# A two-layer transformer kernel: weight loads moved to ScalarE's queue, finish and kept rows spread anew, rank product one step later, first attention on raw transposed rows

**Trace summary.** The page is one execution under the profiler, slowest core; times in us unless marked ns, Lnnn a source line. Parts: engine busy times, 40 slices in busy tenths (PEclk is TensorE's granted clock), DMA queues, the critical chain, the costliest instruction groups (busy, mean ns, idle before and its releaser), DMA issues.

```text
span 1434.8 us, 28298 instructions
## 1 busy us (share of the span) xinstructions
PE 1257.9 (88%) x9316; PEld 783.9 (55%) x9316; DVE 872.1 (61%) x3100; ACT 837.9 (58%) x1593; POOL 596.5 (42%) x775
## 2 busy tenths in 40 slices
PE   3878799999999999999999999999888887988791
PEld 1323355555555555555555556555555555978791
DVE  4464655667675766676667666665666562543384
ACT  3765676677656756675667566755533443544362
POOL 1000133343445344343534254335445455676585
PEclk8978999999999999999999999999989999999996
DMA  9042092000000000000000000000001021465662
GB/s 343 1 179 83 8 5 2 1 8 1 8 9 17 1 8 14 10 8 1 16 8 9 1 16 1 8 3 14 1 21 77 1 88 46 141 193 180 193 213 93
DMA packets 76589, 73.01 MB, mean 51 GB/s; under 512 B 42296, under 2 KB 52928, under 8 KB 76320
## 3 DMA queue, kind: packets, MB, share of 16 engines
q1 hardware_dynamic: 71904, 61.84, 18.1%
q0 software_dynamic: 4544, 9.38, 1.9%
HBM read 39.38 MB, written 31.81 MB: 50 GB/s over the span
## 4 chain that ended last, share of the span: by engine, by line
PE 56%; DVE 15%; ACT 9%; issue 9%; POOL 7%; POOLq 2%; DMA 0%; another core or an unknown queue 0%; SPq 0%; DVEq 0%
PE scores L1737 12%; PE outs L1755 9%; PE outs L1884 7%; PE work L1677 7%; PE work L1784 4%; DVE scores L1244 3%; PE scores L1871 3%; DVE ra L1237 3%; ACT a_buf L960 3%; PE scores L1706 3%; ACT ra L966 2%; POOL choice_rows L906 2%; POOL big L884 2%; PE work L1857 2%; PE work L1845 2%
## 5 line engine op out<-in xcount | busy, mean ns | idle before, releaser
L1244 DVE CUSTOM_DVE_ANT_0 scores<-scores,mask_qk 128x512 f32<-128x512 f32 (+3 forms) x512 | 238.9, 519 | 173.7 <-PE scores L1706 173.5
L954 ACT ACTIVATE big<-scores 128x1024 f32<-128x1024 f32 (+1 forms) x192 | 169.8, 885 | 231.1 <-PE scores L1737 226.8
L801 POOL TENSOR_SCALAR_AFFINE_SELECT big<-big 128x256 f32<-128x256 f32 x256 | 101.2, 408 | 468.4 <-ACT big L954 438.0
L960 ACT ACTIVATE a_buf<-scores 128x1024 f32<-128x1024 f32 x256 | 248.1, 1029 | 44.5 <-PE scores L1871 44.2
L1737 PE MATMUL scores<-ra 64*128 64x512 f32 (+3 forms) x1536 | 184.3, 345 | 13.0 <-ACT a_buf L960 4.7
L821 POOL TENSOR_TENSOR big<-big 128x768 f32<-128x768 f32 x64 | 116.6, 1822 | 133.9 <-issue 53.6
L1737 PEld LDWEIGHTS scores<-ra 64*128 64x128 f32 x1536 | 121.6, 187 | 63.6 <-issue 41.5
L1755 PE MATMUL outs<-big 128*64 128x512 f32 (+3 forms) x1024 | 154.1, 443 | 0.0
L1884 PE MATMUL outs<-a_buf 128*16 128x512 f32 x1024 | 146.8, 648 | 2.0 <-ACT a_buf L960 1.8
L1237 DVE TENSOR_TENSOR ra<-work,ra 128x512 fp32r<-128x512 f32 x128 | 88.4, 691 | 89.8 <-ACT ra L966 89.7
L1028 ACT ACTIVATE big<-scores,b_sb 128x128 f32<-128x128 f32 x312 | 88.0, 368 | 83.9 <-PE scores L1938 57.6
(11 more groups left out here) (222 smaller groups left out, 2343.1 us busy)
## 6 DMA issues: line engine op xcount, KB each, us to landing
a_buf<-in_w SPq DMA_DIRECT2D x78, 256.0 KB
sorted_rows<-xrows SPq DMA_DIRECT2D x34, 520.0 KB, 6.8
qkT<-sorted_rows SPq DMA_DIRECT2D x78, 65.0 KB
a_buf<-in_x SPq DMA_DIRECT2D x8, 256.0 KB, 2.7
x_rows<-x SPq DMA_DIRECT2D x8, 256.0 KB
a_buf<-in_w SPq DMA_DIRECT2D x1, 2048.0 KB, 8.0
ra<-x_rows SPq DMA_DIRECT2D x8, 256.0 KB
a_buf<-choice_rows SPq DMA_DIRECT2D x6, 256.0 KB, 3.7
```

Of the source, the lines that this page charges most:

```text
L954: activation(prob1(g, i), d[:, :, 0:256] if i == 2 else d, ACT.Exp, scale=SCALE1).then_inc(unit_free("pair", g, i), 1)
L960: activation(prob0(c)[:, i * 1024:(i + 1) * 1024], unit_wait(act, "cosine", c, i), ACT.Exp).then_inc(unit_free("cosine", c, i), 1)
L1244: return v.tensor_tensor_reduce(scores_, scores_, mask_qk[:, SEQ - width:SEQ], -1.0, 3e38, ALU.add, ALU.min, neg_max[:, qt, j:j + 1])
```

**Starting point.**

- time, median of 3: 1434.65 us (1430.69 to 1435.87)
- profiled execution: time, span: 1436.96 us, 1434.8 us
- TensorE busy: 1257.9 us (88%)
- VectorE busy: 872.1 us (61%)
- ScalarE busy: 837.9 us (58%)
- GpSimd busy: 596.5 us (42%)
- mean granted TensorE clock: 0.95

**Reference program.**

```python
x = x + attn0(layernorm(x))   # 16 heads of 8, l2-normed q and k, softmax, no mask
x = x + ffn0(layernorm(x))    # top 1 of 8 experts, hidden 32, gelu
x = x + attn1(layernorm(x))   # 16 heads of 64, causal softmax, output projection
x = x + ffn1(layernorm(x))    # top 2 of 8 experts, hidden 512, gelu; ends in its own
                              # layernorm: LN(x + sum of gated experts) * gamma + beta
```

**Modification.** Nine things are done at once.

- The weights of a tile are issued by ScalarE (weights_wanted), six tiles ahead, and no longer by SyncE behind the tile's rows. The first six are issued in step 6 of the last full pass.
- The finish of the first five batches starts at tile LATE.tile + 9 and every 3 tiles, where it was + 5 and every 4; the buffers of its statistics grow from two to three.
- Kept x3 rows are fetched back from tile 13 on, every third tile, where it was tile 30 on, every tile. Sorted rows of the last batch are sent one indirect store a tile, from tile 24, where it was two a tile from 25.
- The rank product (ranks1) and its copy move from step 5 to step 6.
- The first attention reads x transposed from memory (x_T0, a new input that is transposed on the host). Its weights are centred once (column means subtracted by two products with ones and one VectorE operation), and the row's inverse deviation is applied by ScalarE as it copies the projections. Standardize, four transposes and a copy per batch are gone.
- In step 5 the low part of x2 comes ahead of normalize on VectorE.
- The first tile's transposed rows are copied one step earlier on VectorE.
- Behind the loop GpSimd computes all inverse deviations ahead of its sums with x3.
- The last batch's sum with x3 runs on VectorE, and its store waits for that alone.

```diff
-AT_TABLES, AT_SEND, AT_KEPT, AT_BACK = 23, 25, 26, 30
+AT_TABLES, AT_SEND, AT_KEPT, AT_BACK = 23, 24, 22, 13
-FINISH_AT, FINISH_EVERY = LATE.tile + 5, 4
+FINISH_AT, FINISH_EVERY = LATE.tile + 9, 3
...
+    if p == 6:
+        add(t, ("rank", t))
     add(o.pair(2), ("k", o.pair(2)))
     add(o.pair(1), ("mT", o.pair(1)))
...
-        add(h, ("xT0", h))
...
-    if p == 5:
-        add(t, ("rank", t))
...
+            def next_x_T(h):
+                if h:
+                    work_wait(sp, "qkv0", h - 1, TILES - 1)
+                sp.dma_start(xT_h, x_T0[h]).then_inc(x_T_loaded, 16)
...
-                if n >= W1_RING:
-                    sp.wait_ge(hidT_full, n - W1_RING + 1)
-                cols = sp.value_load(expert_at[0:1, n:n + 1], min_val=0,
-                                     max_val=(EXPERTS - 1) * HID1)
-                sp.dma_start(w1_tile(n), w1_1[:, bass.ds(cols, HID1)]).then_inc(
-                    w1_tile_in[n % W1_RING], 16)
...
                 if n == AT_BACK:
+                    sp.wait_ge(kept, 16 * LAST_T)
+                if n == AT_BACK + 3 * LAST_T:
                     sp.wait_ge(kept, 16 * BATCH)
-                if AT_BACK <= n < AT_BACK + BATCH:
-                    sp.dma_start(x3_kept(n - AT_BACK), x3_rows[n - AT_BACK]).then_inc(x3_back, 16)
+                b, k = divmod(n - AT_BACK, 3)
+                if k == 0 and 0 <= b < BATCH:
+                    sp.dma_start(x3_kept(b), x3_rows[b]).then_inc(x3_back, 16)
...
-                if AT_SEND <= n < AT_SEND + TILES:
-                    send_rows(LAST_T, (n - AT_SEND,))
+                if AT_SEND <= n < AT_SEND + TILES * CHOICES:
+                    send_rows(LAST_T, ((n - AT_SEND) // CHOICES,), ((n - AT_SEND) % CHOICES,))
...
             for b in range(LATE.first, LATE.last):
-                inverse_deviations("fin", b, b % 2)
-                if b > LATE.first:
-                    add_x3(b - 1)
-            add_x3(LAST_T)
+                inverse_deviations("fin", b, b % 3)
+            for b in range(LATE.first, LAST_T):
+                add_x3(b)
...
             def qkv_moved(h, t):
                 w = work_wait(act, "qkv0", h, t)
-                copy(qk0(h).rearrange("p (w t n) -> p w t n", w=2, t=TILES)[:, :, t, :],
-                     w[:, 0:2 * DIM].rearrange("p (w n) -> p w n", w=2))
...
+                act.wait_ge(rstd_ready["a0"], h + 1)
+                activation(qk0(h).rearrange("p (w t n) -> p w t n", w=2, t=TILES)[:, :, t, :],
+                           w[:, 0:2 * DIM].rearrange("p (w n) -> p w n", w=2), ACT.Copy,
+                           scale=rstd[:, 1, t:t + 1])
...
+            def weights_wanted(n):
+                chunks[n] = act.value_load(chunk_at[0:1, n:n + 1], min_val=0,
+                                           max_val=(EXPERTS - 1) * CH1)
+                if n >= W1_RING:
+                    act.wait_ge(hidT_full, n - W1_RING + 1)
+                act.dma_start(w1_tile(n), w1_1[:, bass.ds(chunks[n] * P, HID1)]).then_inc(
+                    w1_tile_in[n % W1_RING], 16)
             def hidden_gelu(n):
-                chunk = act.value_load(chunk_at[0:1, n:n + 1], min_val=0,
-                                       max_val=(EXPERTS - 1) * CH1)
+                chunk = chunks.pop(n)
...
-                if (o.i, p) == (LAST_PASS, 0):
+                if (o.i, p) == (LAST_PASS - 1, 6):
                     act.wait_ge(tables_ready, 1)
+                    for n in range(W1_AHEAD):
+                        weights_wanted(n)
                 if o.pair(-1) is not None:
                     inverse_sums(o.pair(-1))
                     sums_inverted(o.pair(-1))
...
             dve.wait_ge(first_in, 16 * 2)
+            dve.wait_ge(sums_full, 1)
+            v.scalar_tensor_tensor(wqkv0_sb[:], outs[:, 0, 0:3 * DIM], -1.0 / DIM, wqkv0_sb[:],
+                                   ALU.mult, ALU.add).then_inc(weights_centred, 1)
...
+                if (o.i, p) == (LAST_PASS - 1, 7):
+                    x_T_moved(0)
                 if (o.i, p) == (LAST_PASS, 0):
-                    for n in range(3):
-                        x_T_moved(n)
+                    x_T_moved(1)
+                    x_T_moved(2)
...
-                if p == 3 and h is not None:
-                    standardize("a0", h, x_in(h), rows_h)
...
-                if p == 5 and o.pair(-1) is not None:
-                    normalize(o.pair(-1))
                 if p == 5 and f is not None:
                     w = work_wait(dve, "x2T", f)
                     dve.wait_ge(x_hi, f + 1)
                     v.tensor_tensor(x2_lo[:], w, x2_hi[:].bitcast(F32),
                                     ALU.subtract).then_inc(free_of("x2T", f), 1)
-                if p == 5 and t is not None:
+                if p == 5 and o.pair(-1) is not None:
+                    normalize(o.pair(-1))
+                if p == 6 and t is not None:
                     ranks_moved(t)
-                if p == 6 and t is not None:
                     slots1(t)
                     gates1(t)
...
-            scaled(LAST_T)
+            link(scaled(LAST_T))
+            v.tensor_tensor(chosen(LAST_T, 0), chosen(LAST_T, 0), x3_kept(LAST_T),
+                            ALU.add).then_inc(out_last, 1)
...
+            for j in range(2):
+                last = mm(outs[j * D1:(j + 1) * D1, 0, 0:3 * DIM], ones[:], wqkv0_sb[:], start=True,
+                          stop=True)
+            last.then_inc(sums_full, 1)
...
+                if p == 6 and t is not None:
+                    ranks1(t)
                 if o.pair(2) is not None:
                     project("k", 1, o.pair(2))
...
-                if p == 4 and h is not None:
-                    pe.wait_ge(rows_ready["a0"], h + 1)
-                    transposes(rows_h, "xT0", h)
...
-                if p == 5 and t is not None:
-                    ranks1(t)
```

More of the change, by code:

```diff
@@ L53 @@
 BIAS_PARTS, SEL_ROWS = 3, 4
-W1_RING = RING
+W1_RING, W1_AHEAD = RING, 6
 FILL = TILES * CHOICES
@@ L259 @@
 X_IN = VSTAT + 2 * TILES * H0 * VCOLS
-ROWS_H = X_IN + 2 * SEQ
-XT_H = ROWS_H + SEQ
+XT_H = X_IN + 2 * SEQ
 NORMS = XT_H + SEQ
@@ L280, with layers_kernel @@
 SPARSE = FINISH + EARLY.last * SEQ
-def layers_kernel(nc, x, wqkv0, g_scale, wg0, s0, bias_ln0, w1_0, b1_0, w2_0, b2_0,
+def layers_kernel(nc, x, x_T0, wqkv0, g_scale, wg0, s0, bias_ln0, w1_0, b1_0, w2_0, b2_0,
                   wq1, wk1, wv1, wo1, wg1, bg1, w1_1, b1_1, w2_1, b2_1, gamma, beta,
@@ L328, in layers_kernel @@
         stats = sb("stats", [P, TILES, 6])
-        mean = sb("mean", [P, 2, TILES])
+        mean = sb("mean", [P, 3, TILES])
         halves = sb("halves", [P, TILES])
-        var_eps = sb("var_eps", [P, 2, TILES])
-        rstd = sb("rstd", [P, 2, TILES])
-        shift = sb("shift", [P, 2, TILES])
+        var_eps = sb("var_eps", [P, 3, TILES])
+        rstd = sb("rstd", [P, 3, TILES])
+        shift = sb("shift", [P, 3, TILES])
         res0 = sb("res0", [P, TILES, DIM])
@@ L402, in layers_kernel @@
         xT_a = a0_part(XT_A, SEQ)
-        rows_h = rows_of(a0_part(ROWS_H, SEQ))
         xT_h = a0_part(XT_H, SEQ)
@@ L517, in layers_kernel @@
         x_loaded = [sem(f"x_loaded{i}") for i in range(2)]
+        x_T_loaded = sem("x_T_loaded")
+        sums_full = sem("sums_full")
+        weights_centred = sem("weights_centred")
         x_taken = sem("x_taken")
@@ L567, in layers_kernel @@
         out_ready = sem("out_ready")
+        out_last = sem("out_last")
         out_sent = sem("out_sent")
@@ L635, in _ @@
                 sp.dma_start(dst, src).then_inc(first_in, 16)
+            next_x_T(0)
             sp.dma_start(x_in(1), x[1]).then_inc(x_loaded[1], 16)
@@ L654, in _ @@
                 zero_fill(n)
+            next_x_T(1)
             def next_x(h):
@@ L658, in next_x @@
                 sp.dma_start(x_in(h), x[h]).then_inc(x_loaded[h % 2], 16)
+                next_x_T(h)
             sp.wait_ge(bias_split, 1)
@@ L713, in finished_rows @@
                 for b in range(group.first, group.last):
-                    sp.wait_ge(out_ready, b + 1)
+                    if b < LAST_T:
+                        sp.wait_ge(out_ready, b + 1)
+                    else:
+                        sp.wait_ge(out_last, 1)
                     sp.dma_start(out[b], chosen(b, 0)).then_inc(out_sent, 16)
@@ L813, in sum_blocks @@
                     pool.wait_ge(parts_ready, h * GROUPS0 + 1)
-                if p == 3 and h is not None:
-                    pool.wait_ge(rows_ready["a0"], h + 1)
                 if p == 5 and f is not None:
@@ L840, in second_rows, with send_rows @@
                 nc.gpsimd.tensor_copy(xrows[:, :, 1, 0:DIM], xn).then_inc(rows_full, 1)
-            def send_rows(t, tiles):
-                if 0 in tiles:
+            def send_rows(t, tiles, choices=range(CHOICES)):
+                if 0 in tiles and 0 in choices:
                     pool.wait_ge(rows_full, t + 1)
@@ L850, in send_rows @@
```

(71 more changed lines are left out.)

**Forecast.** TensorE was taken to bound the attention passes; in the tile loop it stood waiting for other engines. Passes 8, finish 8, SyncE 6, early weights -3, start 1 and end 2 gave 22 us, so 1412 us; range 1396 to 1428.

**Effect.** Faster: a run takes 1.8% less time than it did.

The changed kernel takes 1410.45 us (median of 4 runs, 1404.56 to 1410.89), the kernel before 1435.2 us beside it; the ratio is 0.982, with a 95% interval of 0.9801 to 0.984. The profiled execution has a span of 1409.2 us, 25.6 us less than that of before.

What follows compares the result with a forecast made beforehand.

Steps and rivals of the forecast that it cites:

- the hole at the first chosen rows: Tile loop: VectorE stands 9.5 us for the first finished batch's chosen rows; finishing four tiles later gains 8 us.
- SyncE's relief: Tile loop: weights on ScalarE's queue and kept rows spread cut TensorE's and its weight load's waits for sorted rows; 6 us gained.
- The block of six weight issues: Ahead of the last sums: ScalarE pays for six early weight loads; 3 us lost.
- The passes: Eight attention passes: fewer transposes and the rank product moved out of step 5; about 11 us together, 8 counted.
- the start: Start of the kernel: centred weights replace standardize, transposes and copy, but column sums precede the statistics; 1 us gained.
- the half that was forecast: Attention passes: half the rank product's wait for VectorE comes back after its move to step 6; 6 to 8 us gained.
- The end: Behind the loop: the last power no longer stands behind a sum, and the last sum leaves GpSimd; 2 us gained.
- The rival on the slower side: Tile loop: ScalarE can't hold one more issue per tile; 0.5 us over 78 tiles, 39 us, about 1452 us; slower 0.08.

**Why the prediction was right, and which step of it was not.**

The change made the kernel 1.8% faster, 1410.45 us, inside the range that was forecast (1396 to 1428) and 1.5 us from the likeliest value of 1412. The main cause is that ScalarE issues the tile weights. SyncE needed 1.1 us for each issue, two a tile, 2.2 us; TensorE needs 1.9 us for a tile. With the weights on ScalarE the tile loop went from 154.4 to 137.6 us in the whole change and to 136.2 us where that was the only part done; with everything else of the change left in and the weights back on SyncE the loop took 153.5 us. So this one part makes the loop's gain of 16.8 us; the whole profiled gain is 25.6 us.

Not all of that reaches the end. ScalarE's first six issues, made in a row ahead of the loop, cost time there, so that the part as a whole is worth about 8 us: 1418.35 us with the weights back on SyncE for 1410.45 us, and 1426.18 us for 1434.49 us where it was the only part done. With SyncE issuing those six and ScalarE all the others the kernel took 1402.17 us, 16 us less than with all weights on SyncE. The start and the passes give another 11.9 us, of which only 3.5 us were traced to one part, the place of the rank product.

The weights also went to a DMA queue of their own, and no run separates that from the issue time. Against the queue as the cause speaks SyncE's pace: it was 1.1 us an issue already for the first twelve tiles, with no wait in front, and it was the same in the changed kernel for the rows of 65 KB alone as for rows and weights of 256 KB in turn.

- **The step that failed: the hole at the first chosen rows.** The prediction gave 8 us of the loop's gain to the finish (the summing and normalizing of the first five batches) starting four tiles later, because VectorE had stood 9.5 us for rows that were not there. The sums were not too early; their load was issued late, by the same SyncE that was behind with everything. With the finish at its old place in the changed kernel VectorE stood 3.0 us, the loop was 3.5 us shorter rather than longer, and the kernel took 1406.71 us, no slower. With the weights on ScalarE as the only part done, so with the finish at its old place as well, it stood 3.5 us. With the finish at its new place and the weights on SyncE the hole was 1.4 us and the loop still took 153.5 us.
- **The term that was too small: SyncE's relief.** It was counted at 6 us, by the waits for sorted rows that TensorE showed, 6.8 and 5.1 us. It is the whole of the loop's gain, 17 to 18 us. Two more lines of the same wait in the profile of before, 3.6 and 2.3 us for the other bank, were left out, and part of the lateness showed in the hole. What sizes the term is the pace of the issues: 2.2 us against 1.9 us a tile, over the some 63 tiles of that stretch (1067 matmuls, 17 a tile), gives 19 us, an estimate from these numbers. That SyncE was the one behind is seen by its own waits, 0.2 us in 162. The two errors add up to almost the right term, 14 us forecast for 16.8 measured; that is luck.
- **The Trainium skill's page "DMA: Bandwidth & Descriptors", section "Issuing engines are not separate DMA queues",** says that issuing from several engines saves only the sequencer's time to initiate a DMA, which is usually small beside the transfer. The runs agree with the first half: what was saved is issue time. How it compares with the transfer did not decide here: two issues of 1.1 us took longer than TensorE's 1.9 us a tile, and so they set the pace.
- **The block of six weight issues, forecast as 3 us lost: 5.3 us were lost in that stretch, and the block alone costs 7.4 us.** ScalarE issues for 5.7 us ahead of the logarithm of the softmax sums, 1.05 us for each issue with its register load; TensorE waits 5.7 us for the bank that the logarithm frees, and then its projection of 32 products takes 6.79 us at a granted clock of 0.57, where it takes 3.84 us at 1.00 when SyncE issues those six. The forecast had the pause too short and did not have the clock behind it.
- **The passes, forecast as 8 us and the start as 1 us: together 11.9 us by the seventh batch.** The first x3 sum comes 3.9 us earlier, but at 357.3 to 360.1 us in kernels whose program is the same up to there, so that the start is known to about 3 us only. The rank product's wait for VectorE, 10.4 us in five passes, became a wait of the product behind it of 6.1 us: 4.3 us won, nearly the half that was forecast, because in step 6 the rank product holds a bank until VectorE comes to it. Put back in step 5 it costs 3.5 us over six passes, though the whole kernel was no slower then (1408.86 us). How the other 4.5 us of the passes divide between the raw transposed rows and the low part of x2 coming earlier on VectorE is open, as neither was run alone; with the rank product in step 5 and the low part early its wait was 8.0 us for 10.4.
- **The end, forecast as 2 us: 1.9 us.** From the last scatter to the end 25.1 us became 23.1 us.
- **The rival on the slower side, that ScalarE can't hold one more issue a tile, did not come.** In the full stretches of the loop each issue takes 0.35 us there, beside a register load that ScalarE made for each tile before as well, and ScalarE still stands idle about 0.75 us a tile for TensorE.

**What to carry to other kernels.**

When an engine that only issues transfers shows almost no waits through a stretch, suspect it, however small its busy share: compare its time per round of issues with what the computing engine needs, move one of the two streams to an engine with slack, and see whether it waits then. Here its waits went from 0.2 to 21.7 us. Waits that seem to have causes of their own (late inputs here, a load that came too late there) can be one late queue; relieve the queue before rearranging its consumers. Moving issues is not free at the place where they are put: six in a row ahead of a result that TensorE needs cost 7.4 us, and belong where nothing waits for their engine.

**What the runs showed that was not expected.**

- SyncE was saturated with only 0.33 us of every 1.1 us recorded as an issue. What fills such a round can be read on ScalarE, whose six issues in a row came every 1.05 us: the chain shows two pieces of the register load that holds the address (line 1033, 0.28 and 0.15 us) ahead of each issue (line 1037, 0.35 us), and in the rest short steps of 0.03 to 0.04 us. Whether SyncE's round is filled in the same way is not shown.

```profile
1178.93 0.36 ACTq L1037
1179.32 0.28 ACTq L1033
1179.63 0.15 ACTq L1033
1179.99 0.35 ACTq L1037
```

- The Trainium skill's page "Perfetto Trace Analysis", section "What "DMA-bound" means", takes an issuing engine whose track is solid with DMA slices as the sign; by that sign SyncE, three tenths filled, would not have been suspected. Here the sign was the absent waits.
- After one pause of 5.7 us TensorE's granted clock was 0.57 in the 7 us from 1186 us on, nearly all of it at the lower of its two levels (1.2 and 2.4 GHz), so the pause cost 3 us more in the projection behind it (6.79 us for 3.84 us). The projection was slow in all four kernels with the six issues ahead of it (5.49 to 6.79 us, behind pauses of 4.9 to 5.8 us); with these six, or all weights, on SyncE it took 3.84 us, and 3.65 us in the kernel before.
